# A graph-attention kernel's sort: VectorE prepares two units ahead, in another order within its step

### Which function is being tuned?

```python
qkv = x @ qkv_w + qkv_b                       # q: 4x8, k: 4x8, v: 4x16 per node
qe = q[s] * scale + (edge_attr @ q_rpe_w + q_rpe_b)
ke = k[t] + (edge_attr @ k_rpe_w + k_rpe_b)
ve = v[t] + (edge_attr @ v_rpe_w + v_rpe_b)
compat = jnp.einsum('ehd,ehd->eh', qe, ke)
m = segment_max(compat, s);  ex = exp(compat - m[s])
attn = ex / (segment_sum(ex, s)[s] + 1e-16)
out = segment_sum((ve * attn[..., None]).reshape(e, 64), s)
return layernorm(x + out)
```

### Which lines change?

VectorE's step u prepared unit u+1, with the four picks of unit u-1 spread between the parts of the preparation, and ended with the dot products of unit u-2. Now it begins with the dot products of unit u-2, forms the one-hots that read loaded rows for unit u+2, makes the four picks of unit u-1, and ends with the remaining one-hots and the ranks of unit u+2. Two units are prepared before the loop. The instructions, the buffers and all other engines' programs are the same.

```diff
             def step(u, j, turn):
-                ahead, ahead_turn = slot(j, turn, -1)
+                ahead, ahead_turn = slot(j, turn, -2)
                 behind, _ = slot(j, turn, 1)
                 before, _ = slot(j, turn, 2)
-                if not ends(u, 1):
-                    turned(u + 1, ahead, ahead_turn)
-                if not starts(u, 1):
-                    pick(u - 1, behind, 0)
-                    pick(u - 1, behind, 1)
-                if not ends(u, 1):
-                    at_dst(u + 1, ahead)
-                if not starts(u, 1):
-                    pick(u - 1, behind, 2)
-                    pick(u - 1, behind, 3)
-                if not ends(u, 1):
-                    hots(u + 1, ahead)
-                    ranks(u + 1, ahead)
                 if not starts(u, 2):
                     dots(u - 2, before)
+                if not ends(u, 2):
+                    turned(u + 2, ahead, ahead_turn)
+                    at_dst(u + 2, ahead)
+                if not starts(u, 1):
+                    for m in range(CT):
+                        pick(u - 1, behind, m)
+                if not ends(u, 2):
+                    hots(u + 2, ahead)
+                    ranks(u + 2, ahead)
 
             if general:
                 dve.wait_ge(dst_in, 16)
-            turned(0, 0, 0)
-            at_dst(0, 0)
-            hots(0, 0)
-            ranks(0, 0)
+            for u in range(2):
+                turned(u, u, 0)
+                at_dst(u, u)
+                hots(u, u)
+                ranks(u, u)
             steps(dve, step)
```

### What did one profiled run look like?

How to read it: one execution, slowest core, us unless ns; L and a number is a source line. 1 busy time by engine, 2 the same in 40 slices (tenths; PEclk the granted TensorE clock), 3 DMA queues, 4 the chain that set the end, 5 groups by cost and what they waited for, 6 DMA issues and landing times. The chain is left out here.

```text
span 5635.7 us, 116746 instructions
## 1 busy us (share of the span) xinstructions
PE 4360.8 (77%) x22339; PEld 3851.5 (68%) x22339; DVE 4790.8 (85%) x19984; ACT 1654.4 (29%) x6580; POOL 3456.8 (61%) x3934
## 2 busy tenths in 40 slices
PE   2656788888878888888887788788888855757776
PEld 2546777777777777777777677677777744646665
DVE  5998888888888888888888888888888857989998
ACT  3983222222222222222222222222222211212222
POOL 0004777777777777777777777777777762323332
PEclk7996655555555555555556655655555557989998
DMA  2103444444444444444444444444444447868885
GB/s 69 42 0 98 125 125 124 125 124 126 124 126 124 126 125 125 124 126 124 125 124 125 124 125 125 125 124 126 124 126 124 125 122 270 319 256 308 323 318 214
DMA packets 628020, 821.66 MB, mean 146 GB/s; under 512 B 216072, under 2 KB 561865, under 8 KB 614987
## 3 DMA queue, kind: packets, MB, share of 16 engines
q1 hardware_dynamic: 510165, 373.02, 26.6%
q0 software_dynamic: 117824, 448.32, 21.4%
HBM read 644.87 MB, written 176.01 MB: 146 GB/s over the span
## 5 line engine op out<-in xcount | busy, mean ns | idle before, releaser
L525 POOL DMA_INDIRECT rec_dram<-recs,place_i x3232 | 3157.0, 977 | 1458.2 <-issue 920.1
L632 PE MATMUL ps_look<-free_rec,lo_hotT 128*128 128x98 f32 x6464 | 2230.3, 447 | 0.0
L650 PE MATMUL ps_feat<-w_in,edge_in 115*128 115x128 f32 x6464 | 2138.4, 433 | 0.0
L632 PEld LDWEIGHTS ps_look<-free_rec,lo_hotT 128*128 128x128 f32 x6464 | 1698.4, 321 | 144.0
L650 PEld LDWEIGHTS ps_feat<-w_in,edge_in 115*128 115x128 f32 x6464 | 1705.6, 322 | 0.3
L626 PE MATMUL ps_cnt<-hi_hot,lo_hot 128*128 128x98 bf16 x3232 | 894.6, 277 | 688.5 <-ACT free_rec L667 672.5
L667 ACT ACTIVATE free_rec<-ps_cnt 128x98 f32<-128x98 f32 x3232 | 812.9, 252 | 1592.6 <-PE ps_cnt L626 1580.3
L569 DVE CUSTOM_DVE_ANT_0 picked<-hi_hot,ps_look 128x98 f32<-128x98 bf16 x3232 | 687.8, 249 | 565.0 <-PE ps_look L632 526.3
L626 PEld LDWEIGHTS ps_cnt<-hi_hot,lo_hot 128*128 128x128 bf16 x3232 | 442.1, 137 | 896.9 <-ACT free_rec L667 882.0
L561 DVE SCALAR_TENSOR_TENSOR matches<-src_b,src_f,ps_const 128x128 bf16<-128x128 int16 x3232 | 923.2, 338 | 0.0
L914 PE MATMUL ps_sum<-msg,ident 128*128 128x256 f32 x2744 | 681.2, 410 | 295.6 <-DVE msg L1130 295.6
(11 more groups left out here) (139 smaller groups left out, 2934.9 us busy)
## 6 DMA issues: line engine op xcount, KB each, us to landing
lo_b<-lo_dram SPq DMA_DIRECT2D x808, 128.0 KB
src_b<-src_dram SPq DMA_DIRECT2D x808, 128.0 KB
dst_b<-dl_dram SPq DMA_DIRECT2D x808, 96.0 KB
rec_dram<-recs,place_i POOLq DMA_INDIRECT x3232
edge_in<-in_attr SPq DMA_DIRECT2D x808, 36.0 KB
w_in<-kv_dram SPq DMA_DIRECT2D x808, 36.0 KB
kv_dram<-kvt SPq DMA_DIRECT2D x14, 336.0 KB, 2.6
xt<-in_xT SPq DMA_DIRECT2D x14, 224.0 KB, 3.2
```

The lines of the kernel that those rows point to most:

```text
L525: pool.indirect_dma_start(rec_dram[:, :], bass.IndirectOffsetOnAxis(place_i[j][:, m:m + 1], 0), recs[j][:, m, :], None).then_inc(scattered ...
L632: last = nc.tensor.matmul(ps_look[j % 2][:, m, 0:NB], lo_hotT[j][:, P * m:P * (m + 1)], free_rec[m % 2][:, :], start=True, stop=True)
L650: last = nc.tensor.matmul(ps_feat[j][:, m, :], edge_in[j][0:K_ROWS, tile], w_in[j][0:K_ROWS, :], start=True, stop=True)
```

### How long did it take before?

| | |
|---|---|
| time, median of 3 runs (lowest to highest) | 5642.84 us (5641.17 to 5645.71) |
| the profiled execution: its own time, its span | 5637.44 us, 5635.7 us |
| busy over the span | PE 77%, PEld 68%, DVE 85%, ACT 29%, POOL 61% |
| mean granted TensorE clock | 0.631 of full speed |

### Faster or slower?

| | before | after |
|---|---|---|
| time, median of 8 runs (lowest to highest) | 5642.37 us (5639.2 to 5645.71) | 5669.43 us (5664.06 to 5673.88) |
| profiled execution: its own time, its span | 5637.44, 5635.7 us | 5664.31, 5662.6 us |
| scatters: busy in all, mean, median | 3157.0 us, 977 ns, 958 ns | 3183.8 us, 985 ns, 962 ns |

A forecast was written before the change was run, and what follows sets the result against it. The prediction took GpSimd's never-stopping scatters to bound the kernel, so only time before, behind or inside a scatter counts. Its sum was 5642.8 − 1.5 = 5641 us, range 5618 to 5660 us.

The forecast's parts named there:

- the pace: In the sort, GpSimd's 3,232 scatters never stop: 4,142 us, with 0.305 us idle before each and no starving for a unit.
- preparing ahead and handing over sooner: TensorE starts without VectorE, and units are handed over some 4 us sooner; both gains end as more waiting elsewhere.
- The rival it feared: VectorE's loop, held by record copy or earlier loads, stretches 2% past GpSimd's 5.12 us: 81 us added, 5723 us; called unlikely.
- the fill: Before the first scatter: it waits for one unit's picks, not two, 1.0 us less, and perhaps half a microsecond of waiting.
- another overlap with VectorE's work: Inside the scatters: their 977 ns mean might move by 5 ns either way, 16 us in all.

### Why was the prediction wrong?

**The main cause.** GpSimd's indirect DMAs (the scatters) set the sort's pace, and one of them gets longer when one of VectorE's two one-source compares (`tensor_scalar` from SBUF to SBUF, 0.48 us) is running at its start. The change puts these two side by side, where two picks had stood between them. Now a scatter under way delays the first compare, and the second, right behind it, is still running when the next scatter starts: in one trace that happened 180 times, for 32.8 us, and in the kernel before it never did. In two traces from one chip the scatters' time over their median rose from 57.0 to 78.0 us and their whole time by 24.3 us, of the 25.7 us between those two profiled executions. With the compares written in a form that does not disturb the scatters both orders took the same time, 5574.3 and 5575.1 us. With the picks alone put back between the compares the changed kernel was 14.9 us faster than the kernel before (5616.1 against 5630.9 us), where as changed it is 27.5 us slower (5659.3 against 5631.8 us).

**Right: the pace.** The prediction said that GpSimd never stops, so that only what lies before, behind or inside one scatter can change the time. The gaps stayed at 0.305 us each, and in eight traces of six kernels the time less the scatters' own stayed between 2474 and 2481 us, while the time went from 5575 to 5664 us.

**Right: preparing ahead and handing over sooner bring nothing.** Both ended as other waits: VectorE's 565 us of waiting before the picks, mostly for TensorE's lookups, became 626 us for loads. The rival it feared, buffers that come round slower than GpSimd needs them because the loads are wanted a unit sooner (81 us), did not come: GpSimd's gaps did not grow, and with the compares rewritten 265 us of that wait were still there and the time was the same as without it.

**Right and too small to matter: the fill.** The first scatter was forecast 1.0 to 1.5 us sooner, since it waits for the picks of one unit and not of two; it started 1.0 us sooner in the first pair of traces and 0.5 us in the second.

**Wrong: the size of the overlap, and its place in the argument.** The prediction named the very term, "another overlap with VectorE's work", sized it at 5 ns a scatter either way, 16 us, and left it out of its sum of 5641 us. It measured 983.1 − 975.6 = 7.5 ns in the pair of traces from one chip, 24 us, all on the losing side. The step that failed is this term: the 5 ns came from no row. The prediction took the scatters' mean of 977 ns as it stood, did not set it against their median of 958 ns, and did not follow the 61 us between the two to what made them; 51 of these lie on scatters that start under a `tensor_scalar`. So this term could give back up to 61 us, nothing that the prediction had read bounded it on the other side, and which way the new order would move it was not worked out. With the term at its measured size, 24 us in this pair and 27 us in the first, the sum comes to 5665 to 5668 us; the measured time is 5669 us, and the range ended at 5660 us.

By the Trainium skill, "SBUF — State Buffer", section "Who interferes with whom", VectorE and GpSimd share one pair of SBUF ports under an exclusive lock, `tensor_scalar` can enter the modes that take it, and an instruction with one SBUF input outside those modes cannot. The runs agree: written as `tensor_tensor` with a PSUM operand, and so with one SBUF input, the compares held no scatter (mean 958 ns). The same section has the lock held for the whole instruction, the second to start waiting until the first ends; here a compare that started 50 to 350 ns after the start of a scatter of 958 ns took its usual 480 ns, so for a scatter the measurement decides against that.

### What carries over to other kernels?

Where one instruction, repeated, sets the pace, compare its mean with its median and find out what the long ones have in common, before sizing a reordering on other engines: the order of work on an engine with time to spare can lengthen the instructions of the one that has none. Here a VectorE form that is slower by itself (0.68 instead of 0.49 us) made the kernel before 56 us faster and took the changed one to the same time. And where two instructions can each hold the bottleneck engine, try something between them that cannot: here two picks between the compares took 33 us off the scatters' time over their median (78.0 to 44.8 us). That is no rule: with one unit ahead and the compares side by side the same kind of loss (75.5 us over the median) fell for the most part on the first compare, and why it meets so many starts there is open.

### What did the runs show of the hardware?

- A scatter is open to a compare at two spots only. At its start the added time is the compare's remaining run less 120 ns, up to some 0.3 us. Compares that start 350 to 500 ns after a scatter's start add 19 to 57 ns in the mean in the kernel before (7 to 74 ns over the six traces with these compares). In the kernel before, compares that start at any other time during a scatter add 3 ns or less.
- It works both ways. In the kernel before, compares that start 450 to 550 ns after a scatter's start last 0.65 to 0.66 us instead of 0.48, and those that start 500 to 700 ns after it end near 1.18 us after that start. Compares that start 30 to 80 ns before a scatter's start last 0.51 us on average and leave the scatter as it was.
- One-hots and ranks with an operand in PSUM (0.34 to 0.68 us each) ran under scatters at no cost to them.
- An undisturbed scatter took 958 or 959 ns in seven traces and 962 in one, although another trace of the same program had 959; over 3,232 scatters such 4 ns are 12.9 us, so the first pair of traces put half of the loss in the wrong place. What differs between them was not found.
